# A macaron layer on one core: VectorE's sums before its evictions in some pairs, and one block of down products moved in the last pair

### Which function is being tuned?

```python
x = x + 0.5 * ffn(layernorm(x))        # x is 16 x 256 x 256, float32
x = x + decay_mix(layernorm(x))        # einsum('bes,st->bet', x, Wr + Wc) + bias
x = x + 0.5 * ffn(layernorm(x))        # the same weights again

def ffn(x):                            # HIDDEN 256, INTER 1024
    x = fwht(x * SU_ug) / SCALE
    x_up = x @ W_up.T * (Wscale_ug[:INTER] * SCALE)
    x_gate = x @ W_gate.T * (Wscale_ug[INTER:] * SCALE)
    x = silu(x_gate) * x_up
    x = fwht(x * SU_dp) / SCALE
    return x @ W_down.T * (Wscale_dp * SCALE)
```

### What does the change do?

In odd pairs `y_add(GATE, v)` stands ahead of the evictions of C12 and C22 of the pair before; in even pairs it stays behind them. In pairs 2 and 6 `c22_add(GATE, v)` stands ahead of `lo_tile(v - 1, C22)`. In the last pair the two blocks of down products stand behind the second and the fourth stretch of steps; before, behind the first and the second. No instruction is added or taken away.

```diff
     D_SLOTS = [(1, 1, 1, 0), EVEN, EVEN, ODD, EVEN, ODD, EVEN, ODD, EVEN, ODD, EVEN, ODD, EVEN, (0, 1, 1, 1), (1, 1, 1, 0),
-               (1, 1, 0, 0)]
+               (0, 1, 0, 1)]
...
+            BIAS_IN = (2, 6)
...
                 if v in EVICT_IN:
                     evict_down(EVICT_IN[v])
+                if v % 2:
+                    y_add(GATE, v)
                 if v:
                     up_tile(v - 1, C12)
                     up_tile(v - 1, C22)
-                y_add(GATE, v)
+                if v % 2 == 0:
+                    y_add(GATE, v)
                 if v:
                     lo_tile(v - 1, C11)
                     lo_tile(v - 1, C12)
                     up_tile(v - 1, C21)
+                    if v in BIAS_IN:
+                        c22_add(GATE, v)
                     lo_tile(v - 1, C22)
                 else:
                     act_lo(KC - 1, KC - 1)
                     mix_weight(LAST_MIX, 1, mixv, mixv, (mixv_ready, 2 * LAST_MIX + 2), mixv_weighted)
-                c22_add(GATE, v)
+                if v not in BIAS_IN:
+                    c22_add(GATE, v)
```

### What did one profiled run look like?

How to read it: one execution, slowest core, us unless ns; L and a number is a source line. 1 busy time by engine, 2 the same in 40 slices (tenths; PEclk the granted TensorE clock), 3 DMA queues, 4 the chain that set the end, 5 groups by cost and what they waited for, 6 DMA issues and landing times.

```text
span 509.9 us, 8444 instructions
## 1 busy us (share of the span) xinstructions
PE 500.9 (98%) x3098; PEld 304.2 (60%) x3098; DVE 427.2 (84%) x753; ACT 285.2 (56%) x508; POOL 203.1 (40%) x200
## 2 busy tenths in 40 slices
PE   7999999999999999999999999999999999999997
PEld 6544555655665566556665556565555656655586
DVE  8988876999989899999999799989899665575661
ACT  4986846445444543735656675658645766455510
POOL 1998999423051242612604653408512272000000
PEclk9999999999999999999999999999999999999999
DMA  7914020202001020130320053010431035010012
GB/s 259 355 28 90 16 41 2 41 2 42 0 11 33 0 42 0 23 64 0 59 45 2 2 102 43 0 44 17 88 84 42 1 64 123 1 42 0 2 43 82
DMA packets 55602, 24.68 MB, mean 48 GB/s; under 512 B 49388, under 2 KB 52232, under 8 KB 55560
## 3 DMA queue, kind: packets, MB, share of 16 engines
q1 hardware_dynamic: 55560, 24.14, 19.4%
HBM read 7.88 MB, written 4.19 MB: 24 GB/s over the span
## 4 chain that ended last, share of the span: by engine, by line
PE 87%; DVE 10%; issue 2%; ACT 0%; DVEq 0%; POOL 0%; POOLq 0%; ACTq 0%
PE Dn L852 26%; PE U L835 12%; PE G L835 12%; PE G L876 9%; PE U L876 9%; PE T L835 8%; PE T L876 7%; DVE xs L1523 2%; DVE a L1494 2%; PE Dn L869 1%; PE G L852 1%; PE T L852 1%; DVE rmax L1317 1%; DVE T L1504 1%; DVE wn L1512 1%
## 5 line engine op out<-in xcount | busy, mean ns | idle before, releaser
L852 PE MATMUL Dn<-wdn,act 128*128 128x256 f16 x1200 | 147.0, 273 | 0.0
L852 PEld LDWEIGHTS Dn<-wdn,act 128*128 128x128 f16 x1200 | 117.1, 98 | 34.4 <-issue 2.0
L1140 ACT ACTIVATE act<-a 128x512 f16<-128x512 f32 x81 | 50.4, 627 | 71.5 <-DVE a L1470 37.2
L564 POOL TENSOR_TENSOR nmean<-mv,mone 128x4 f32<-128x4 f32 x23 | 7.5, 324 | 171.2 <-DVE mv L1360 171.1
L835 PE MATMUL G<-xT,wug 128*128 128x512 f16 x276 | 67.3, 379 | 0.1
L835 PE MATMUL U<-xT,wug 128*128 128x512 f16 x276 | 67.1, 379 | 0.0
L1475 DVE SCALAR_TENSOR_TENSOR act<-act,a 128x512 f16<-128x512 f16 x81 | 66.4, 837 | 0.0
L1186 ACT ACTIVATE sil<-G,sug 128x512 f32<-128x512 f32 x48 | 32.6, 682 | 38.5 <-PE G L835 38.3
L835 PEld LDWEIGHTS U<-xT,wug 128*128 128x128 f16 x276 | 27.0, 98 | 32.3
L835 PE MATMUL T<-xT,wug 128*128 128x512 f16 x192 | 44.0, 379 | 0.0
L990 ACT ACTIVATE xn<-xs,nmr,rstd 128x256 f32<-128x256 f32 x78 | 40.8, 590 | 5.6 <-POOL nmr L570 4.6
(11 more groups left out here) (240 smaller groups left out, 966.5 us busy)
## 6 DMA issues: line engine op xcount, KB each, us to landing
xs<-in_L_attn_x_dram SPq DMA_DIRECT2D x7, 512.0 KB, 11.4
out_dram<-xs SPq DMA_DIRECT2D x14, 256.0 KB, 2.0
wn<-in_L_ffn_W_up_dram SPq DMA_DIRECT2D x4, 256.0 KB, 4.2
wn<-in_L_ffn_W_gate_dram SPq DMA_DIRECT2D x4, 256.0 KB, 4.4
wds<-in_L_ffn_W_down_dram SPq DMA_DIRECT2D x2, 512.0 KB, 6.4
xs<-in_L_attn_x_dram SPq DMA_DIRECT2D x2, 256.0 KB, 4.0
out_dram<-xs SPq DMA_DIRECT2D x4, 128.0 KB, 1.9
mix_bc<-in_L_attn_weight_dram SPq DMA_DIRECT2D x1, 256.0 KB, 7.0
```

What stands on the lines that cost most here:

```text
L852: mm = pe.matmul(into[t // 2][:, (t % 2) * D:(t % 2 + 1) * D], acts[SLOT_OF[K]][:, a, t * P:(t + 1) * P], wdn[:, c, w, :], start=(c == 0 a ...
L1140: sc.activation(acts[SLOT_OF[K]][:, HI], a32_of[A32_SLOT[N]], ACT.Copy, scale=1.0 / LO_UP)\
```

### What were the times without the change?

| | |
|---|---|
| time, median of 3 runs | 512.14 us (511.97 to 512.39) |
| the profiled execution | 511.71 us, its span 509.9 us |
| TensorE matmul busy | 500.9 us (98% of the span), 3098 instructions |
| VectorE busy | 427.2 us (84%) |
| ScalarE busy | 285.2 us (56%) |
| GpSimd busy | 203.1 us (40%) |
| granted TensorE clock | full in all 40 slices |
| chain that ended last | PE 87%, DVE 10%, issue 2% |

### What did the forecast say?

TensorE, 98% busy, was taken to set the end of the Strassen stage, so VectorE-caused waits lengthen the kernel. Terms 3.2 + 0.95 + 0.05 = 4.2 us gained gave 507.9 us, likely 506.9 to 509.8 us.

### Did it help?

New time over old: 0.9933, so faster.

| | before | after |
|---|---|---|
| median | 512.06 us (4 runs, 511.70 to 512.39) | 508.53 us (4 runs, 508.52 to 508.85) |
| ratio, 95% interval | | 0.9933 (0.9916 to 0.9950) |
| the profiled execution, its span | 511.71 us, 509.9 us | 508.52 us, 506.7 us |
| TensorE matmul busy | 500.9 us (98%) | 500.0 us (99%) |
| VectorE busy | 427.2 us (84%) | 428.5 us (85%) |

The kernel became 3.5 us (0.7%) faster. Forecast were 507.9 us and a range of 506.9 to 509.8 us.

A forecast was written before the change was run, and what follows sets the result against it.

The forecast's parts named there:

- The main cause: Odd pairs evicting a down block: six TensorE waits for the gate sum behind two evictions go, 0.53 us each, 3.2 us together.
- The correction for modelled ends: Down products, modelled busy 1.47 us, are followed after 1.31 us; so each shown TensorE wait hides a further 0.16 us.
- The C22 sum of pair 6: TensorE's one wait on wn L1512, behind a low half, goes with the C22 sum first: 0.95 us gained.
- Counting nothing for the later evictions: Odd pairs: two evictions and ScalarE's high halves come some 0.7 us later; counted as no loss.
- The last pair: Its 0.2 + 0.16 us wait gets a down block before it; about 0.3 us given back at its C22 sum; 0.05 us.
- gain coming back: High end of the range: a third to a half of the gain returns as new TensorE waits for VectorE.

### Why the prediction of 507.9 us came near, and which of its terms were wrong

**The main cause was named and sized rightly.** TensorE sets the end of this kernel, and in each of the six odd pairs that also evict a down block it waited for VectorE's gate sum, which stood behind two evictions. The forecast was 6 x 0.53 = 3.2 us. With only these six sums moved, TensorE gained 3.26 us from the start of the Strassen stage to pair 13, and the kernel took 508.69 us; with the whole change it takes 508.53 us, against about 512.05 us before. So these six moves are the gain.

**The correction for modelled ends held.** The listed waits were 0.37 us each; the forecast added 0.16 us, because a down block counted as busy for 1.47 us is followed 1.31 us after its start when nothing holds the next product. Each pair gained 0.52 to 0.54 us.

**The C22 sum of pair 6 was mis-sized.** The forecast put 0.95 us on it as clear gain. It took away 0.99 us, and 0.67 us of that were lost 5 us later. The silu behind the sum and ScalarE's cast came sooner, GpSimd's low half started ahead of VectorE's scan instead of behind it, the scan took 2.06 instead of 1.22 us, and TensorE waited 0.52 us for the UP sum behind the scan. With this move alone the kernel took 511.40 us against 512.03 us, and TensorE kept 0.35 of 1.02 us (the fastest executions differ by 0.30 us). With two low halves of GpSimd in that pair made small, VectorE's order unchanged, the scan took 1.22 us again and the changed kernel 507.86 us. With the UP sum put ahead of the scan nothing was won (508.71 us): the scan was held all the same, and TensorE waited 0.83 us for the down eviction that now came late. The cause is the hold, and where the sum stands decides only who pays.

**Counting nothing for the later evictions was the step that failed.** The forecast judged the 0.7 us delay of two evictions by who waits for them: ScalarE is 56% busy, and the bank is wanted much later. That holds in the six pairs, which show no new wait. But pair 1, with no down eviction and no wait to remove, got the same order. There the C22 eviction, which reads two SBUF tensors, slid from just ahead of a GpSimd sum to 0.04 us behind its start, and took 1.78 instead of 0.74 us. The delay of 0.5 us went through VectorE's statistics, GpSimd's bias addition, VectorE's next eviction and ScalarE's bank copy, and TensorE lost 0.68 us in pair 2, 20 us later. With pair 1 alone put back the wait was gone, 0.57 us of the loss came back and the kernel took 508.07 us; with that GpSimd sum made small and VectorE's order kept, the eviction took 0.74 us and TensorE got back 0.69 us.

**Small terms.** The C22 sum in pair 2 took away 0.16 us, which the forecast left out, as no wait was listed there; with pair 1 put back 0.12 us of that was lost again one product later. The last pair gave 0.17 us, not 0.05 us; that was read from the traces and not tried alone. The sum of all terms is 3.2 + 0.99 + 0.16 + 0.17 - 0.68 - 0.67 = 3.17 us where the forecast had 4.2 us. The range had allowed for gain coming back "as TensorE runs ahead of a VectorE that is 84% busy"; what came back did not come from VectorE being too busy, since no new wait appeared in the runs that took away one hold or the other. No run took away both.

By the traces the gain fell 1.0 us short of the forecast. That the medians show 3.53 us, nearer to it, is likely luck: the executions of one kernel differ in how late they get going, as the last section shows.

The Trainium skill's page "SBUF — State Buffer", section "Who interferes with whom", says that "a DVE instruction with two SBUF inputs contends with a GpSimd instruction that reads SBUF", that the ports they share are an exclusive lock and the order of issue decides who blocks, and that a VectorE instruction with at most one SBUF input, outside the perf modes that use two ports, does not contend. These traces agree: the eviction and the scan above were held, 1.78 and 2.06 us, only where GpSimd had begun first; and the C22 gate sum, with one operand in PSUM, took 0.68 us in the middle of a GpSimd addition of 2.36 us.

### What carries over to other kernels?

Move an instruction only where there is a wait to remove: the six pairs with a listed wait gave everything, and of the two pairs that were given the same order without one (pair 1 and the last) pair 1 cost 0.57 us. When VectorE's order changes, look at which of its instructions with two SBUF operands now start while GpSimd is at work, and count the hold, not only the delay. An instruction with an operand in PSUM is the one to put into such a stretch.

### What did the runs show of the hardware?

A held VectorE eviction ended 0.55 us behind the GpSimd instruction that held it: at 277.25 us behind the sum of pair 1 (275.43 to 276.70 us), and at 289.24 us before and 289.77 us after behind the bias addition (286.33 to 288.69 us, 286.85 to 289.22 us). Not held, it takes 0.74 us. GpSimd's spans are rough, so the evidence is VectorE's: 0.74 or 1.78 us for the same eviction, 1.22 or 2.06 us for the same scan, switched by the size of GpSimd's instruction alone.

Executions differ at their very start, in code that all these kernels share. The 28 warm-up matmuls of the first microseconds took 4.73 us in the profiled execution of before, 4.81 us after, and 6.29 us in the one with the six sums alone; the Strassen stage then began at 258.12, 258.09 and 258.80 us. In the traces these matmuls start 213 ns apart at first and 112 ns apart later. The faster pace begins at 4.4 us before and 4.6 us after, and not before all 28 have started in the execution with the six sums alone. The trace's record of the granted clock fits: its first entry, full clock (2.4 GHz), stands at 4.47 us before, 4.65 us after and 7.84 us in the execution with GpSimd's sum of pair 1 made small, which began the stage at 258.83 us; the trace of the six sums has no entry. Ahead of the first entry the page prints full clock too, but the record holds nothing there, and half the pace fits the lower level, 1.2 GHz. With the rise at 6.18 us (pair 6's C22 sum alone) the stage still began at 258.11 us; the three executions whose warm-up batch ran at the slower pace to its end began it 0.7 us later and took 0.5 to 0.8 us more than the fastest of their own kernels. So most of the spread goes with when the clock rises; what makes it rise sooner or later was not tried. This is the likely reason why the medians differ by 3.53 us where the traces account for 3.17 us, though the median execution of before was not traced. The fastest runs (511.65 us of all before, 508.52 us after) differ by 3.13 us.
